# Counting edges by source quarter and destination, in four sets per tile, in place of by destination half over all sources

**Profile.** One profiled execution on the slowest core, in us unless ns is written; L12 is line 12 of the kernel. 1 busy time (PEld: TensorE's weight loads), 2 busy tenths in 40 slices (PEclk: granted clock), 3 DMA queues, 4 the chain that ended last, 5 costly groups with the idle time before them and its releaser, 6 DMA issues.

```text
span 1292.5 us, 18066 instructions
## 1 busy us (share of the span) xinstructions
PE 1218.9 (94%) x7330; PEld 631.4 (49%) x7330; DVE 694.6 (54%) x1287; ACT 411.0 (32%) x517; POOL 152.5 (12%) x230
## 2 busy tenths in 40 slices
PE   4899999999599999998899999999999999999994
PEld 2344444455466666665444555555444444444441
DVE  8988885787465555555754333231244444344343
ACT  4333333454454444443544112321212111111110
POOL 2110101133200000002531000000000112112100
PEclk9999999999699999999999999999999999999996
DMA  9600004045787677756641111230122200011001
GB/s 370 252 19 30 23 28 144 17 173 203 290 312 239 236 236 243 241 190 200 228 170 43 66 66 65 82 114 33 57 106 82 98 1 33 33 49 50 33 17 45
DMA packets 53081, 158.91 MB, mean 123 GB/s; under 512 B 6106, under 2 KB 6362, under 8 KB 52992
## 3 DMA queue, kind: packets, MB, share of 16 engines
q1 hardware_dynamic: 35616, 94.04, 20.3%
q0 software_dynamic: 9024, 33.56, 7.2%
q10 hardware_dynamic: 8352, 30.09, 6.6%
HBM read 109.55 MB, written 48.11 MB: 122 GB/s over the span
## 4 chain that ended last, share of the span: by engine, by line
PE 67%; DMA 2%; DVE 2%; ACT 1%; issue 1%; POOL 1%; ACTq 0%; DVEq 0%; SPq 0%; POOLq 0%
PE ps_t L1755 8%; PE ps_e L1252 8%; PE ps_t L1785 8%; PE ps_t L1737 8%; PE ps_e L1237 7%; PE ps_t L1710 7%; PE ps_t L1804 7%; PE ps_t L1747 7%; PE ps_t L1824 3%; PE ps_e L1220 2%; PE ps_t L1833 1%; DMA BIG<-results,slot_i 1%; DMA results<-BIG 1%; PE ps_t L1697 1%; PE ps_t L1794 0%
## 5 line engine op out<-in xcount | busy, mean ns | idle before, releaser
L1252 PE MATMUL ps_e<-BIG 128*128 128x512 f16 (+1 forms) x576 | 128.1, 379 | 0.0
L1285 DVE SCALAR_TENSOR_TENSOR BIG<-BIG 128x1024 f16<-128x1024 f32 x68 | 82.3, 1224 | 63.7 <-ACT BIG L1106 63.1
L531 PE MATMUL ps_l<-BIG 128*128 128x512 f16 x480 | 114.4, 391 | 1.1 <-DVE BIG L681 1.1
L1710 PE MATMUL ps_t<-BIG 128*128 128x512 f16 x480 | 108.2, 387 | 6.7 <-ACT BIG L1603 6.7
L1237 PE MATMUL ps_e<-BIG 128*128 128x336 f16 (+2 forms) x864 | 111.3, 291 | 1.3 <-ACT BIG L1111 0.8
L1785 PE MATMUL ps_t<-BIG,X 128*128 128x512 f16 x480 | 105.2, 379 | 0.0
L1755 PE MATMUL ps_t<-BIG,X 128*128 128x512 f16 x480 | 103.9, 379 | 0.0
L1737 PE MATMUL ps_t<-BIG 128*128 128x512 f16 (+2 forms) x576 | 103.0, 340 | 0.0
L1237 PEld LDWEIGHTS ps_e<-BIG 128*128 128x128 f16 x864 | 79.6, 98 | 32.9 <-ACT BIG L1111 1.0
L573 PE MATMUL ps_l<-BIG 128*128 128x512 f16 x400 | 88.4, 379 | 1.1 <-DVE BIG L817 1.1
L1804 PE MATMUL ps_t<-BIG,B 128*128 128x512 f16 x400 | 88.0, 379 | 0.0
(11 more groups left out here) (225 smaller groups left out, 1576.3 us busy)
## 6 DMA issues: line engine op xcount, KB each, us to landing
BIG<-w SPq DMA_DIRECT2D x60, 512.0 KB, 4.4
xs<-BIG SPq DMA_DIRECT2D x3, 3584.0 KB, 31.4
X<-x SPq DMA_DIRECT2D x18, 512.0 KB, 7.6
results<-BIG ACTq DMA_DIRECT2D x16, 512.0 KB, 4.6
stage_t<-s SPq DMA_DIRECT2D x32, 256.0 KB, 3.3
g_row<-xs ACTq DMA_DIRECT2D x14, 512.0 KB, 4.4
rows<-BIG SPq DMA_DIRECT2D x10, 512.0 KB, 2.6
xres<-X ACTq DMA_DIRECT2D x10, 512.0 KB, 4.1
```

The costliest lines, as they stand in the source:

```text
L531: mm = pe.matmul(h_ps[:, h, :], xT[:, j % 2, a, k, :], w[:, k, b, h * HALF:(h + 1) * HALF], start=bool(first and (j or i % 3 == 0)), stop= ...
L1252: mm = pe.matmul(y_ps(m)[:, h * HALF:(h + 1) * HALF], hT[:, a, k, at:at + n], w2s[:, k, b, h * HALF:(h + 1) * HALF], start=(k == 0 and a + ...
L1285: dve.scalar_tensor_tensor(lo_, src, WS, hi_, ALU.mult, ALU.subtract).then_inc(w_lo, 1)
L1710: mm = pe.matmul(ps[:, 4 + 2 * (j % 2) + h, :], XT[:, k, a, j * P:(j + 1) * P], halves[:, h, k, b, :], start=(k == 0 and a + b == 0), stop ...
```

**Old kernel.**

| | us |
|---|---|
| median of 3 runs (lowest to highest) | 1291.83 (1291.41 to 1295.49) |
| profiled execution, its own time | 1294.23 |
| its span in the trace | 1292.5 |
| first count on TensorE starts | 14.47 |
| first counts of the second tile start | 32.90 |
| last counts end, about | 209.15 |
| product with the counts starts | 223.97 |

**Reference program.**

```python
# x: 1250 x 1024, 20000 edges (src, dst), sorted by dst
def L0_gnn(x, edge_index, W, b):
    row, col = edges and one self edge per node
    h = x @ W.T + b
    deg = zeros(1250).at[row].add(1.0)
    norm = deg[row] ** -0.5 * deg[col] ** -0.5
    return segment_sum(norm[:, None] * h[col], row, num_segments=1250)

x = x + L0_gnn(layernorm(x), stack([src, dst]), ...)
x = x + L0_ffn(layernorm(x))                # 8 experts, top 2
x = x + L1_gnn(layernorm(x), src, dst, ...) # mean over incoming edges, two layers
x = x + L1_ffn(layernorm(x))
```

**Modification.** A tile's 128 destinations are split into four quarters of 32. One set of a turn is a chunk of one quarter. The source's number is taken apart: its quarter of 32 in a tile of 128 goes into the short code together with the destination (4 x 32 = 128 places), and the rest (tile and place in the quarter, up to 384 places) is the long code. So the codes are 384 and 128 wide; on TensorE `pieces(a)` gives one matmul of 384 columns, for the fourth set three of 128. A turn has four sets, and a tile has at least four turns and one of the loop. The counts in PSUM are then laid by source quarter and destination, and are turned round in two rounds: first into B1 (twelve transposes), then from B1 into B0 (ten). Which chunks a quarter spans is found from the least and the largest destination of each chunk, read from a second copy of `dst` laid by rows; GpSimd takes part in splitting the source's number.

```diff
-LEAST = 8
+LEAST = 4
-HOT = NP + 64
+LOW = 384
+HOT = LOW + P
...
-                        act.activation(B0[:, t, :], cnt, ACT.Copy, accum_out=indeg[:, t:t + 1]).then_inc(cnt_free, 1)
+                        if t:
+                            act.wait_ge(flipped, 4 * t - 2)
+                        act.activation(counts, cnt, ACT.Copy).then_inc(cnt_free, 1)
...
-                    def flip_back(t, r):
-                        act.wait_ge(flipped, 2 * t + r + 1)
-                        act.activation(B1[:, 5 * r:5 * r + 5, t * P:(t + 1) * P], flip.rearrange("p (j n) -> p j n", j=5), ACT.Copy).then_inc(flip_out, 1)
+                    def flip_back(t, s):
+                        act.wait_ge(flipped, 4 * t + s + 1)
+                        if s < 2:
+                            act.activation(B1[:, :, t * P + 64 * s:t * P + 64 * s + 64].rearrange("p j (a r) -> p a j r", a=2),
+                                           flip[:, 0:6 * P].rearrange("p (a j r) -> p a j r", a=2, r=32)[:, :, 0:NT, :], ACT.Copy).then_inc(flip_out, 1)
+                        else:
+                            act.activation(B0[:, t, (s - 2) * 5 * P:(s - 1) * 5 * P], flip[:, 0:5 * P], ACT.Copy,
+                                           accum_out=indeg[:, s - 2, t:t + 1]).then_inc(flip_out, 1)
...
                     for t in range(1, NT):
                         counted(t - 1)
+                        if t >= 2:
+                            flip_back(t - 2, 3)
+                        norm(t)
                         flip_back(t - 1, 0)
-                        norm(t)
                         flip_back(t - 1, 1)
                         put(t)
+                        flip_back(t - 1, 2)
...
-                        for c_, wd_ in COLS:
-                            for a in range(2):
-                                one = hot[2 * pair + a]
-                                mm = pe.matmul(cnt[64 * a:64 * a + 64, c_:c_ + wd_], one[:, NP:HOT], one[:, c_:c_ + wd_], start=start, stop=False,
-                                               skip_group_check=True, tile_position=(0, 64 * a))
+                        for a in range(4):
+                            for c_, wd_, at in pieces(a):
+                                mm = pe.matmul(cnt[:, at:at + wd_], hot[slot][:, a, LOW:HOT], hot[slot][:, a, c_:c_ + wd_], start=start and a < 3,
+                                               stop=False, skip_group_check=True)
...
                         for u in range(LEAST):
+                            if t:
+                                linear(t - 1, range(12 * u, 12 * u + 12))
+                                if u == 0:
+                                    pe.wait_ge(cnt_free, t)
...
                             count((LEAST * t + u) % RING, u == 0).then_inc(hot_used, 1)
-                            if t and u % 2:
-                                linear(t - 1, range(6 * u - 6, 6 * u + 6))
-                            if t and u in (1, 3):
-                                flips(t - 1, u // 2)
-                            if u == 6:
+                            if t:
+                                flips(t - 1, u)
+                            if u == (1 if t else 2):
                                 turn(t)
...
-                        for a in range(2):
-                            one, k = hot[2 * pair + a], bass.ds(at[a], 1)
-                            dve.tensor_scalar(one[:, NP:HOT], iota[:, t * P + 64 * a:t * P + 64 * a + 64], edges[:, 1, k], None, ALU.is_equal)
-                            ins = dve.tensor_scalar(one[:, 0:NP], iota, edges[:, 0, k], None, ALU.is_equal)
+                        for a in range(4):
+                            one, k = hot[slot][:, a, :], bass.ds(at[a], 1)
+                            dve.tensor_scalar(one[:, LOW:HOT], iota[:, 0:P], edges[:, 1, k], -float(P * (4 * t + a)), ALU.subtract, ALU.is_equal)
+                            ins = dve.tensor_scalar(one[:, 0:LOW], iota[:, 0:LOW], edges[:, 0, k], None, ALU.is_equal)
...
+                        if u == 0:
+                            if t >= 2:
+                                leave(t - 2, 1)
+                                own(t - 2)
...
+                            split(t)
...
+                        if u == 2:
+                            if t >= 2:
+                                leave(t - 1, 0)
...
                            degree(t - 1)
+                        if u == 3 and t + 1 < NT:
+                            moment(t + 1)
```

More of the change, by code:

```diff
@@ L46 @@
 CHP = CH + LEAST + 1
-HOT = NP + 64
+LOW = 384
+HOT = LOW + P
+CM = 2 * P
 NOWHERE = 2047
@@ L175, in front @@
                 w1s = BIG[:, 28672:36864].rearrange("p (k h f) -> p k h f", k=KD, h=2)
-                hot = [X[:, 5:NT, :].rearrange("p j d -> p (j d)").bitcast(F16)[:, i * HOT:(i + 1) * HOT] for i in range(7)]
-                more_hot = sb("more_hot", [P, 2 * RING - 5, HOT], F16, c)
-                hot += [more_hot[:, i, :] for i in range(2 * RING - 5)]
+                hot = [X[:, 5 + i, :].bitcast(F16).rearrange("p (a n) -> p a n", a=4) for i in range(RING)]
+                more_hot = sb("more_hot", [P, 6144], F16, c)
+                hot.append(more_hot[:, 0:4 * HOT].rearrange("p (a n) -> p a n", a=4))
+                counts = more_hot[:, 4 * HOT:4 * HOT + 4 * LOW]
                 edges = sb("edges", [P, 2, CHP], F32, c)
[L181 to L185, removed]
+                span = sb("span", [NT, 2, 4], F32, c)
+                turns = sb("turns", [NT, 4], F32, c)
+                span_i = sb("span_i", [NT, 4], I32, c)
+                ring = more_hot[:, 0:6144].bitcast(F32).rearrange("p (r n) -> p r n", r=3)
                 bias = sb("bias_l0", [P, D], F32, c)
@@ L220, in front, with pieces @@
                 m_ps = [ps[:, 5, :].bitcast(F16), ps[:, 6, :].bitcast(F16)]
[L221 to L225, removed]
+                there = flat[0:NT, 6 * HALF:8 * HALF].rearrange("p (a c) -> p a c", a=4)
+                flip = ps[:, 7, :].bitcast(F16)
+                def pieces(a):
+                    return [(0, LOW, a * HALF)] if a < 3 else [(i * P, P, i * HALF + LOW) for i in range(3)]
+                names = "e_in b_in x_pad consts edges_f member_ok there_ok picked span_ok hot_ok hot_used more more_used cnt_free cm_in numbers rows_ok raw_ok split_ok"
+                (e_in, b_in, x_pad, consts, edges_f, member_ok, there_ok, picked, span_ok, hot_ok, hot_used, more, more_used, cnt_free, cm_in, numbers, rows_ok, raw_ok, split_ok) = (sem(n) for n in names.split())
                 names = "flipped flip_out deg_part own_ok deg_ok dinv_ok stats moments root n32_ok hi_ok lo_ok turned x_out w_hi w_lo"
@@ L322, in _ @@
[L322 to L327, removed]
+                    pool.affine_select(out=ident[:, :], in_=ident[:, :], compare_op=ALU.not_equal, fill=1.0,
+                                       base=0, pattern=[[-1, P]], channel_multiplier=1).then_inc(consts, 1)
@@ new lines, in _ @@
+                    pool.tensor_scalar(src_part, raw[:, 0, :], -255.5, 1 / 512, ALU.add, ALU.mult).then_inc(split_ok, 1)
+                    pool.wait_ge(split_ok, 1)
+                    pool.tensor_scalar(src_tile, src_tile, MAGIC, MAGIC, ALU.add, ALU.subtract).then_inc(split_ok, 1)
+                    pool.wait_ge(split_ok, 2)
+                    pool.tensor_scalar(src_part, src_part, MAGIC, MAGIC, ALU.add, ALU.subtract).then_inc(split_ok, 1)
+                    pool.wait_ge(split_ok, 4)
@@ new lines, in _ @@
+                    pool.tensor_tensor(offset, src_tile, src_part, ALU.subtract).then_inc(split_ok, 1)
+                    pool.memset(minus_half[:, :], -0.5).then_inc(numbers, 1)
+                    pool.memset(ident32[:, :], 0.0).then_inc(numbers, 1)
+                    pool.memset(ones32[:, :], 1.0).then_inc(numbers, 1)
+                    pool.wait_ge(numbers, 5)
+                    pool.affine_select(out=ident32[:, :], in_=ident32[:, :], compare_op=ALU.not_equal, fill=1.0,
+                                       base=0, pattern=[[-1, P]], channel_multiplier=1).then_inc(numbers, 1)
@@ L409, in _ @@
                         counted(t - 1)
+                        if t >= 2:
+                            flip_back(t - 2, 3)
+                        norm(t)
                         flip_back(t - 1, 0)
-                        norm(t)
                         flip_back(t - 1, 1)
                         put(t)
+                        flip_back(t - 1, 2)
                     counted(NT - 1)
-                    flip_back(NT - 1, 0)
-                    flip_back(NT - 1, 1)
+                    flip_back(NT - 2, 3)
+                    for s in range(4):
+                        flip_back(NT - 1, s)
                     def expert_hi(i):
@@ L494, in turn, with count, flips @@
                         mm.then_inc(turned, 1)
-                    def count(pair, start):
-                        for c_, wd_ in COLS:
-                            for a in range(2):
```

(175 more changed lines are left out.)

89 lines of the change are left out of this document (40 added, 49 removed).

**Outcome.** Faster: a run takes 0.63% less time than it did.

| | before | after |
|---|---|---|
| median of 6 runs each, us | 1294.85 (1291.41 to 1295.77) | 1285.97 (1282.63 to 1288.64) |
| span of the profiled execution | 1292.5 | 1283.2 |
| first count on TensorE | 14.47 | 16.59 |
| TensorE begins the second tile (before with counts, after with the linear layer) | 32.90 | 29.41 |
| last counts end | 209.15 | 201.40 |

The ratio is 0.9937 (95% interval 0.9924 to 0.9950): by it 8.2 us faster; the two medians lie 8.9 us apart. In the profiled executions the product starts 9.6 us earlier and the span is 9.3 us shorter, so the first stage holds the gain and the rest passes it on.

What follows compares the result with a forecast made beforehand. The prediction took TensorE to set the first stage's pace from the second tile, with VectorE slack. Its terms, 8 + 3 - 1 + 1 = 11 us saved, gave 1281 us, between 1272 and 1291.

Steps and rivals of the forecast that it cites:

- TensorE's saving: First stage, TensorE: counting 1.8 us less, twelve more transposes 0.9 us; net about 0.9 us per tile, 8 us for nine.
- The price of a new turn: Counting on TensorE: a turn streaming 1536 columns instead of 1280, at the same rate, takes 0.73 us; five take 3.6 us.
- VectorE is slack in later tiles: First stage after the first tile: VectorE's coding, five turns at 7.7 us against 11.0 for nine pairs, is slack.
- the stalls stay as they were: Spare-buffer refills in the first stage: stalls (1.67 us idle, then lower clock) stay; sixth turn one tile in four, tenth one in five.
- Preparation: Before the first counts: more steps, so counting starts about 1 us later.
- The first tile: Start of the first stage, where little else fills TensorE: should gain about 3 us from VectorE's shorter coding.
- The last degrees: End of the first stage: the degrees of the last tile come about 1 us earlier.
- The way to the other side: Normalising, splitting, turning within two turns: TensorE waits 2 us per tile, clock falls, about 1303 us; slower given 0.09.

**Why the prediction was right in its sum, and where its steps were off.**

The kernel before took 1294.85 us and the one after 1285.97, a ratio of 0.9937. The forecast was 1281 us (1272 to 1291), 11 us less than the 1291.83 us known then; by the ratio 8.2 us came, and those 1291.83 us lay 3 us under the median of six runs. Direction and stage held. That the size held is in part luck: TensorE's saving was forecast some 10 us too small and its new waits, some 10 us, not at all, and the two cancelled.

**The main cause.** TensorE sets the time of an undisturbed tile, that is one without a turn in the loop beyond the first and without waits of TensorE, and its work per tile fell from 17.82 to 15.75 us. TensorE is busy throughout such tiles (20.00 of 20 us from 80 to 120 us). With TensorE's work alone put back, by repeating transposes until the tile was as long as before, a tile took 17.65 us and the kernel 1301.83 us: the whole gain was gone. With the further loop turns left out of both kernels, every tile from the fourth on took 15.76 us against 17.82, and the kernels 1266.33 against 1280.32 us.

**TensorE's saving per tile was mis-sized.** The step said: counting saves 1.8 us, twelve more transposes cost 0.9, net 0.9 per tile. Measured were 2.19 saved, 0.64 added, 0.47 saved that the sum did not have (five changes of TensorE from its whole array to the two halves that a pair uses), and 0.05 in the linear layer: 2.07 net, 18.6 us in nine tiles where 8 were forecast. The 0.37 us read for five transposes held 0.09 us for the change into the two halves behind them; alone they take 0.28. The price of a new turn was scaled up from pairs read ahead of the linear layer, where it held the change back, 0.08 us: 0.73 forecast, 0.66 measured. Both ways together, the changes were some 0.9 of the 2.07 us. The Trainium skill, "TensorE: Matmul & The Clock Gate", Back-to-back issue gap, gives about 56 ns for an isolated matmul of 128 columns and about 81 ns in a stream with weight loads; the trace has 55 ns in just such a stream (six in 0.33 us), so here the measurement decides for the lower one.

**That VectorE is slack in later tiles and the stalls stay as they were was the step that failed.** TensorE's waits for VectorE after the first tile grew from 9.8 to 20.2 us, 10 us that the sum did not have. VectorE's coding fell by 3.2 us per tile, but TensorE's tile fell too, and VectorE's turns became longer: 1.56 us for 1.22. Where a tile needs a sixth turn, TensorE stands 3.7 us in three waits (2.04 for the refilled spare buffer, 0.89 for the ring buffer behind it, 0.81 for the first turn of the next tile); where it needed a tenth before, 2.15 us. The forecast put such tiles at one in four, for one in five before, and priced the difference at nothing; there were four of ten, for three of ten. In all, their waits were 14.4 us, for 7.1. With the further turns left out, the stage was 19.4 us shorter in the new kernel and 13.0 in the old one. At the start of the third tile 3.92 us came with the new order, in which the linear layer, ahead of the first counts, waits for a copy out of PSUM. With this copy moved forward to the end of the second tile, the product with the counts started 1.6 us earlier in the trace, not 3.9, as TensorE then waited 2.02 us for the next piece of VectorE.

**How near VectorE is.** With 3.1 us per tile added to VectorE alone, so that its coding took about as long as in the kernel before, the kernel took 1304.32 us, 0.75% slower than before, and the tiles that had been undisturbed grew by 0.9 to 2.0 us. So an undisturbed tile got shorter by TensorE's saving, and VectorE's shorter codes were needed for it to be taken: with either engine's work put back the whole gain was gone. How the 8.2 us divide between the two over the first tile and the refills was not measured. In both runs part of the loss is TensorE's clock: the granted clock was below 1.00 in seven (VectorE's work put back) and six (TensorE's) of the nine 20 us windows from 40 to 220 us, and in two in the kernel after.

**The smaller terms.** Preparation was to start counting 1 us later and did so 2.1 us later (16.59 for 14.47). The first tile was to gain 3 us and gained 5.6, so TensorE begins the second tile 3.5 us earlier. The last degrees were to come 1 us earlier; from the last counts to the product it is 1.9 us less (12.95 for 14.82), but twelve linear matmuls of that stretch, 2.6 us, have moved ahead of the last counts, and twelve transposes, 0.64 us, have come into it. TensorE's wait just ahead of the product fell only from 1.14 to 0.92 us, so the degrees gave about 0.2 us.

**The way to the other side** was a wait of 2 us in every tile, behind normalising and splitting in ScalarE and VectorE. It did not come: undisturbed tiles had none. Waits of that size came only in the four tiles with a further turn and at the start of the two tiles after the first (2.36 us for ScalarE, where 1.43 stood before, and 3.92 for VectorE).

**What to carry to other kernels.**

When work on the busiest engine shrinks, ask at once what the second engine's order then does: here 18.6 us less work on TensorE came out as some 8 us, because waits on VectorE doubled. A sum of busy time does not show that; follow one tile with the irregular case in it (the further turn, the first tile of a new order), and ask of each single buffer how long both engines stand while it is refilled. And read the price of a small instruction from a place where its neighbours are of the same kind, since a change of mode is booked on whatever stands ahead of it. If a kernel goes back and forth between modes, count the changes: here ten per tile made nearly half of what a tile gained.

**What the runs showed of the hardware that was not expected.**

A change from whole-array matmuls to pairs in the two column halves costs TensorE about 0.09 us: twelve matmuls took 2.60 us ahead of a transpose and 2.69 ahead of a pair. The change back costs about 0.08: a turn of pairs took 0.56 us ahead of another and 0.64 ahead of the linear layer. A transpose with its own weight load costs 0.055 us in a row of them, six in 0.33 us and, in the kernel with the transposes repeated, eighteen in 1.01 (85.20 to 86.21), so in these rows the loads add nothing that shows. And the same idle time need not cost the same clock: of the 20 us windows with such stalls, two had a granted clock of 0.91 before (120 to 140 and 160 to 180 us, 2.15 us idle each) and one 1.00 (60 to 80 us, 2.8 us idle); after, one had 0.91 (60 to 80 us, 3.0 us idle) and three 1.00 (120 to 180 us, 3.75 to 3.87 us idle). What decides it was not settled.
